# A two-layer graph network on one core: rows of the weighted sums gathered earlier into a deeper ring, weights stored in three pieces, work moved between stages

## The edit

The records of the first sort stay in one buffer from the scores on. The sums take the groups in another order: first the last two, whose rows the scores left in their ring, then 79 to 87, then 0 to 78. Nine groups are gathered while the weights are made; the sums use 15 buffers (2 kept, 7 own, 4 in the records of the second sort, 2 where the weights were made), of which 9 form the ring. The weights are stored by lines 112 to 127, 0 to 63, 64 to 111, and each piece is loaded by group as soon as it is stored. In the sort, two of eleven one-hot chunks are made by ScalarE. The omegas of the second attention are loaded with its weights, ahead of it. The table stage keeps all ten tiles of rows. The filters' hidden layer works on 52 rows in each half of the partitions. The choice of experts takes fewer instructions. The sends are divided anew.

```diff
 def sort_edges(...):
+    BY_ACT = 2
                 def tiles(out, key, o):
-                    o.link(nc.vector.tensor_scalar(out, key, float(TR), None, ALU.is_ge))
-                    for k in range(2, NT):
-                        o.link(nc.vector.scalar_tensor_tensor(out=out, in0=key, scalar=float(TR * k), in1=out,
-                                                              op0=ALU.is_ge, op1=ALU.add))
+                    o.link(nc.vector.tensor_scalar(out, key, -0.5 * (TR - 1), 1.0 / TR, ALU.add, ALU.mult))
+                    o.link(nc.vector.tensor_scalar(out, out, WHOLE, None, ALU.add))
+                    o.link(nc.vector.tensor_scalar(out, out, -WHOLE, None, ALU.add))
...
-                for k in range(NCHUNK):
+                for k in range(NCHUNK - BY_ACT):
...
+                for k in range(BY_ACT):
+                    t0 = (NCHUNK - BY_ACT + k) * W
+                    for t in range(t0, t0 + W):
+                        last = nc.scalar.activation(row_hot[:, t], m.iota_row_b[0:TR, 0:TR], ACT.Abs, scale=-1.0,
+                                                    bias=send0.recs[:, t, 1:2])
+                    last.then_inc(away_made, 1)
+                    act.wait_ge(away_made, k + 1)
+                    nc.scalar.activation(row_hot[:, t0:t0 + W], row_hot[:, t0:t0 + W], ACT.Relu, scale=-1.0,
+                                         bias=m.ones[0:TR, 0:1]).then_inc(act_hot_made, 1)
...
 def edge_scores(...):
+                    if j == 0:
+                        sp.dma_start(rows_r[:, 0, 0:START * GROUP], rows_dram[0:START * GROUP].unsqueeze(0)
+                                     .broadcast_to([TR, START * GROUP])).then_inc(first_spread, 16)
...
 class Rows:
-    NB = 5
+    OWN, SPARE, LATE = 7, 4, 2
+    KEPT = (G0 - 2, G0 - 1)
+    ORDER = KEPT + tuple(range(79, G0 - 2)) + tuple(range(79))
+    GROUPS = ((79, G0), (0, 45), (45, 79))
+    LINES = ((112, P), (0, 64), (64, 112))
+    AHEAD = 11
...
+        flat = [m.XT_all[:, b * Q * W:(b + 1) * Q * W] for b in range(2)]
+        flat += [own[:, b] for b in range(self.OWN)]
+        flat += [spare[:, b * Q * W:(b + 1) * Q * W] for b in range(self.SPARE)]
+        flat += [m.XN_all[:, b * Q * W:(b + 1) * Q * W] for b in range(self.LATE)]
+        first = len(flat)
+        ring = [2 + b for b in range(self.OWN)] + [first - 2, first - 1]
+        self.buffer_of = [i if i < first else ring[(i - first) % len(ring)] for i in range(G0)]
...
 def edge_weights(...):
-                rows.load(sp)
                 sp.wait_ge(weighed, 1)
-                sp.dma_start(weight_dram.rearrange("(p l) h -> p l h", p=P), a).then_inc(stored, 16)
+                for k, (lo, hi) in enumerate(rows.LINES):
+                    sp.dma_start(weight_dram.rearrange("(p l) h -> p l h", p=P)[lo:hi], a[lo:hi]).then_inc(stored[k], 16)
+                for k in range(len(rows.LINES)):
+                    sp.wait_ge(stored[k], 16)
+                    rows.load_weights(sp, weight_dram, k)
...
-                pool.wait_ge(rows.recs_in, 16)
-                for n in range(rows.NB):
-                    rows.gather(n)
+                for i in range(len(rows.KEPT), rows.AHEAD):
+                    rows.gather(i)
...
 def edge_sums(...):
-                for n in range(rows.NB, G0):
-                    pool.wait_ge(summed, n - rows.NB + 1)
-                    rows.gather(n)
+                for i in range(rows.AHEAD, G0):
+                    if rows.before[i] is not None:
+                        pool.wait_ge(summed, rows.before[i] + 1)
+                    rows.gather(i)
...
-                dve.wait_ge(acc_zero, 1)
...
+                    if n == 8:
+                        pe.wait_ge(bias_in, 16)
+                        nc.tensor.matmul(bias_p[:], m.ones[0:1, :], bias_r, start=True, stop=True).then_inc(bias_done, 1)
...
 def sparse_experts(...):
-                for j in range(J):
-                    o.link(nc.vector.tensor_tensor(ahead[:, j + 1], ahead[:, j],
-                                                   rank_p[0:TR, (J + j) * n_exp:(J + j + 1) * n_exp], ALU.add))
+                for e in range(n_exp):
+                    o.mark(nc.vector.tensor_tensor_scan(ahead[:, 1:J + 1, e], m.ones[0:TR, 0:J], totals[:, :, e], 0.0,
+                                                        ALU.mult, ALU.add))
...
 def collect_and_tabulate(...):
-        rows_sb = s.sb("rows", [TR, 2, D])
+        rows_sb = s.sb("rows", [TR, NT, D])
...
-                    if t >= 2:
-                        act.wait_ge(stored[t % 2], 16 * (t // 2))
...
 def first_of(...):
-    for e in range(1, out.shape[2]):
-        o.link(nc.vector.tensor_tensor(out[:, :, e], hit[:, :, e], taken, ALU.is_gt))
-        o.link(nc.vector.tensor_tensor(taken, taken, hit[:, :, e], ALU.max))
+    o.link(nc.vector.tensor_tensor(out, hit, mid(down, 1, NT), ALU.mult))
+    o.link(nc.vector.tensor_reduce(top, out, AX.X, ALU.max))
+    o.link(nc.vector.tensor_tensor(out, out, mid(top, 2, n), ALU.is_equal))
...
 def conv_edges(...):
-        f_p = s.ps("f_p")
-        h_p = s.ps("h_p")
+        h_p = s.ps("h_p", 2)
+        f_p = h_p[:, 512 + 2 * P:512 + 3 * P]
...
                 def turn(i, c, past=True):
+                    if past:
+                        pe.wait_ge(h_ln, n)
...
-                    for q in range(Q):
-                        last = nc.tensor.matmul(h_p[:, q * P:(q + 1) * P], wf1[0:Q * REC1, q], ft[:], start=True, stop=True)
+                    for j in range(2):
+                        for r in range(2):
+                            rows = slice(r * HALF, r * HALF + PAIR)
+                            last = nc.tensor.matmul(h_p[:, r * 512 + j * P:r * 512 + (j + 1) * P], wf1[rows, j], ft[rows, :],
+                                                    start=True, stop=True)
...
 def gps_kernel(...):
-            lo, mid0, mid1, hi = SENT_WHILE_RANKING, SENT_WHILE_RANKING + 10, T0 - 48, T0
+            lo, mid0, mid1, hi = SENT_WHILE_RANKING, SENT_WHILE_RANKING + 10, T0 - 55, T0
...
```

More of the change, by code:

```diff
@@ L30 @@
 PAD_ROW = 999.0
+WHOLE = 1.5 * 2.0 ** 23
 def n_groups(edges):
@@ L669, with attention @@
     LAID = 10 + NT
-def attention(nc, m, name, wq, wk, wv, wo, side, bias=None, omegas=None, held=None, filters=None):
+def attention(nc, m, name, wq, wk, wv, wo, side, bias=None, held=None, filters=None):
     with Stage(nc, name) as s:
@@ L709, in attention @@
             loads.append((bo[:], bias))
[L710 to L713, removed]
         n_loads = 16 * len(loads)
         n_q = NCH * 2
-        L1 = omegas is not None
+        L1 = held is not None
         with s.block() as block:
@@ L736, in _ @@
             def _(pe):
-                pe.wait_ge(loaded, n_loads)
+                if loads:
+                    pe.wait_ge(loaded, n_loads)
                 if held is not None:
                     pe.wait_ge(held.loaded, held.n_loads)
-                pe.wait_ge(ready, 4)
+                pe.wait_ge(ready, 3)
                 def queries(n):
@@ new lines, with __init__ @@
+    SCORES_RING = 5
+    KEPT = (G0 - 2, G0 - 1)
[3 more added lines that the diff above has]
+    AHEAD = 11
+    def __init__(self, nc, s, m, spare, XL_dram):
+        self.nc, self.XL, self.recs = nc, XL_dram, m.recs0
+        W = D + H
+        assert all(g % self.SCORES_RING == self.SCORES_RING - 2 + k for k, g in enumerate(self.KEPT))
+        own = s.sb("xl", [P, self.OWN, Q * W])
+        flat = [m.XT_all[:, b * Q * W:(b + 1) * Q * W] for b in range(2)]
+        flat += [own[:, b] for b in range(self.OWN)]
+        flat += [spare[:, b * Q * W:(b + 1) * Q * W] for b in range(self.SPARE)]
+        flat += [m.XN_all[:, b * Q * W:(b + 1) * Q * W] for b in range(self.LATE)]
+        self.buffers = [x.rearrange("p (q w) -> p q w", q=Q) for x in flat]
+        first = len(flat)
+        self.first_late = first - self.LATE
+        ring = [2 + b for b in range(self.OWN)] + [first - 2, first - 1]
+        self.buffer_of = [i if i < first else ring[(i - first) % len(ring)] for i in range(G0)]
+        self.before = [max([j for j in range(i) if self.buffer_of[j] == b], default=None)
+                       for i, b in enumerate(self.buffer_of)]
+        self.uses = [sum(self.buffer_of[j] == b for j in range(i + 1)) for i, b in enumerate(self.buffer_of)]
+        self.gathered = [None, None] + [s.pool_dma_sem(f"rows{b}") for b in range(2, first)]
+        self.wts = s.sb("wts", [P, G0, Q * H])
+        self.wts_in = [s.nc.alloc_semaphore(f"wts_in{k}") for k in range(len(self.GROUPS))]
+        self.first_of_part = {self.ORDER.index(g) if k else 0: k for k, (g, _) in enumerate(self.GROUPS)}
@@ new lines, in load_weights, with rows, gather @@
+    def load_weights(self, sp, weight_dram, k):
+        part = slice(*self.GROUPS[k])
+        by_group = weight_dram.rearrange("(g p q) h -> p g (q h)", p=P, q=Q)
+        sp.dma_start(self.wts[:, part], by_group[:, part]).then_inc(self.wts_in[k], 16)
+    def rows(self, i):
```

(13 more changed lines are left out.)

271 lines of the change are left out of this document (148 added, 123 removed).

## What the kernel has to compute

```python
# N=1250 nodes, 512 features, 8 heads; src/dst: 40000 edges
xn = layernorm(x)
x = x + gat(xn, edges + self loops) + linear_attention(xn)
x = x + moe_top1(layernorm(x))
xn = layernorm(x)
x = x + convolution(xn, edges, edge_attr) + random_feature_attention(xn)
x = x + moe_top2(layernorm(x))

# gat, the part around the change
x_l, x_r = x @ W_l, x @ W_r
alpha = einsum('ehc,hc->eh', leaky_relu(x_l[src] + x_r[dst], 0.2), att)
ea = exp(alpha - segment_max(alpha, dst)[dst])
w = ea / segment_sum(ea, dst)[dst]
out = segment_sum(w[:, :, None] * x_l[src], dst) + bias
out = elu(out) + x

# convolution: filters of each edge
h = softplus(f_ij @ Wf1 + bf1) - log(2)        # f_ij: 20 columns
W = (h @ Wf2 + bf2) * rcut_ij[:, None]
```

## The kernel as it stood

| what | us |
|---|---|
| median of 3 runs | 3976.33 |
| the profiled execution, its own time | 3979.78 |
| its span | 3978.0 |
| TensorE matmul busy | 3366.0 (85%) |
| VectorE busy | 2258.8 (57%) |
| GpSimd busy | 2042.2 (51%) |
| ScalarE busy | 1520.0 (38%) |

### Profiler output for the unedited kernel

The page is one execution under the profiler, slowest core; times in us unless marked ns, Lnnn a source line. Parts: engine busy times, 40 slices in busy tenths (PEclk is TensorE's granted clock), DMA queues, the critical chain, the costliest instruction groups (busy, mean ns, idle before and its releaser), DMA issues. The chain is left out here.

```text
span 3978.0 us, 42414 instructions
## 1 busy us (share of the span) xinstructions
PE 3366.0 (85%) x12635; PEld 1911.1 (48%) x12636; DVE 2258.8 (57%) x3331; ACT 1520.0 (38%) x4385; POOL 2042.2 (51%) x1879
## 2 busy tenths in 40 slices
PE   6888977999919989547498799999999972999994
PEld 6885433444405445334475344444444442445552
DVE  8862246999967777610323688888888842011111
ACT  0121105999920000211221577777777751000000
POOL 2867776777637777767777444444444402000002
PEclk9999988999959999769799899999999995999997
DMA  2002027888857877356311433333333306232422
GB/s 86 3 3 45 3 44 196 244 238 240 205 112 227 223 213 213 73 163 213 67 10 10 133 91 91 92 95 95 90 91 93 95 15 214 109 115 80 156 77 85
DMA packets 242728, 462.46 MB, mean 116 GB/s; under 512 B 104793, under 2 KB 115121, under 8 KB 242312
## 3 DMA queue, kind: packets, MB, share of 16 engines
q0 software_dynamic: 120000, 305.04, 29.6%
q1 hardware_dynamic: 120263, 151.20, 12.0%
q10 hardware_dynamic: 2304, 4.20, 0.3%
HBM read 410.92 MB, written 48.61 MB: 116 GB/s over the span
## 5 line engine op out<-in xcount | busy, mean ns | idle before, releaser
L2745 PE MATMUL edges_sum_p<-edges_msg,edges_hot 128*125 128x512 f32 x1408 | 618.9, 592 | 1.6 <-DVE all_XT L2613 1.6
L2553 POOL DMA_INDIRECT edges_rows_g<-T,edges_idx x352 | 436.8, 1241 | 151.9 <-issue 82.3
L170 POOL DMA_INDIRECT rec<-sent_recs,sent_place x330 | 404.1, 1225 | 193.1 <-issue 100.9
L170 POOL DMA_INDIRECT rec<-sent_recs,all_place x320 | 389.7, 1218 | 147.5 <-issue 104.8
L1441 POOL DMA_INDIRECT gat_xl<-XL,gat_recs x360 | 352.5, 979 | 186.5 <-issue 107.0
L1798 PE MATMUL sums_sum_p<-gat_xl,sums_hot 128*125 128x512 f32 x720 | 403.1, 653 | 41.8 <-issue 39.5
L2745 PEld LDWEIGHTS edges_sum_p<-edges_msg,edges_hot 128*125 128x125 f32 x1408 | 256.9, 187 | 301.2 <-issue 301.2
L2090 PE MATMUL moe_up_p<-moe_xt,moe_W 128*128 128x512 f32 (+10 forms) x1280 | 395.3, 471 | 6.7 <-DMA moe_W<-in_L_ffn_W 4.1
L2732 PE MATMUL edges_w_p<-filters_wf,edges_ht 128*128 128x512 f32 x704 | 320.3, 598 | 6.5 <-ACT edges_w_p L2681 6.5
L2090 PEld LDWEIGHTS moe_up_p<-moe_xt,moe_W 128*128 128x128 f32 x1280 | 240.0, 193 | 164.7 <-issue 90.0
L2669 ACT ACTIVATE edges_msg<-edges_msg,edges_recs 128x128 f32<-128x128 f32 x1056 | 317.7, 387 | 3.4 <-DVE edges_msg L2602 3.4
(11 more groups left out here) (478 smaller groups left out, 6347.2 us busy)
## 6 DMA issues: line engine op xcount, KB each, us to landing
moe_W<-in_L_ffn_W SPq DMA_DIRECT2D x16, 1024.0 KB, 8.6
moe_W<-in_L_ffn_w_gate SPq DMA_DIRECT2D x8, 2048.0 KB
moe_W<-in_L_ffn_w_up SPq DMA_DIRECT2D x8, 2048.0 KB
moe_W<-in_L_ffn_w_down SPq DMA_DIRECT2D x8, 2048.0 KB
scores_rows_r<-scores_rows SPq DMA_DIRECT2D x15, 750.0 KB
moe_rows<-moe_zeros SPq DMA_DIRECT2D x1, 6400.0 KB, 18.4
gat_xl<-XL,gat_recs POOLq DMA_INDIRECT x360, 3.8
edges_rows_g<-T,edges_idx POOLq DMA_INDIRECT x352, 3.6
```

The source lines that it names most:

```text
L170: self.nc.gpsimd.indirect_dma_start(out=self.dram[:, :], out_offset=IndirectOffsetOnAxis(ap=self.place[:, j:j + 1], axis=0), in_=self.recs ...
L2553: nc.gpsimd.indirect_dma_start(out=rows_g[:, b, q, :], out_offset=None, in_=table[:, :], in_offset=IndirectOffsetOnAxis(ap=idx[:, b, q:q + ...
L2745: last = nc.tensor.matmul(sum_p[0:TR, part * 512:(part + 1) * 512], hot[:, b, q], msg[:, b, q, F1 + part * 512:F1 + (part + 1) * 512], sta ...
```

## Measured

New time over old: 0.989, so faster.

The kernel after takes 3936.34 us (median of 4 runs, 3929.83 to 3939.89), the kernel before 3977.58 us (4 runs, 3975.22 to 3981.82): a ratio of 0.989, 95% interval 0.9878 to 0.9903. It is 41 us faster, about a third of the forecast gain. The profiled execution of after took 3929.83 us, its fastest, so the two profiles differ by 50 us (spans 3978.0 and 3928.0) where the medians differ by 41.

What follows compares the result with a forecast made beforehand. Most stages were taken to have their own binding engine, GpSimd's gathers for the sums and TensorE for the filters' stage; 53 + 7 + 12 + 10 + 8 - 4 + 28 = 114 us from 3976 gave 3862 us, between 3836 and 3893.

Steps and rivals of the forecast that it cites:

- the sums: Weighted sums, bound by GpSimd's gathers at 5.0 us a group: last matmul near 1581 us instead of 1638, 57 us.
- the filters' hidden layer: Edge filters in the convolution: pairs of 52 rows overlap in the array, up to 47 us, 28 taken after switching.
- the sort: Two of eleven one-hot chunks at 4 us leave VectorE, with three instructions for nine before them: 12 us gained.
- the last experts: Shorter choice chains before the last experts: 8 us gained.
- first attention: It waits for GpSimd's sends; seven fewer at 1.53 us give 10 us.
- The 18 additional sends beside the sums' tail: Behind the sums' gathers, 54 sends of 1.5 us each reach past the tail, so 53 us remain of 57.
- The second attention: Bound by its sends: 167 for 158 cost 14 us, the table stage's earlier end returns 10, net 4 us lost.
- The five sends fewer ahead of the routed rows: Fewer GpSimd sends ahead of the routed rows: 7 us gained.
- The way to slower: Halves do not overlap, the transpose stalls TensorE 1.5 us in 88 groups (132 us): near 4022 us; slower 0.02.

## Afterwards

### Why the prediction missed: the sums start no earlier, and the products next to the pairs pay for them

The forecast was 3862 us, a gain of 114; the kernel takes 3936.34, a gain of 41 by the medians and 50 between the profiles. Faster was right, the size and the range (3836 to 3893) weren't. Two terms missed by most of it: the sums (24.9 us in the profiles for 57) and the filters' hidden layer (5.0 for 28). The scores, the sort and the last experts took another 17, while the stretch from the sums to the convolution gave 4.5 more than forecast, and the tables and weights 4 that no term had.

What made the kernel faster is, in the profiles' 50 us: the sums with 25, where GpSimd has 316 gathers left to make instead of 340 (30 us less, 13 of them lost to a wait) and the last matmul comes 9.7 us behind the last of them instead of 17.5; sort and first attention with 18; the rest in small terms. What kept it from more is that the start of the sums is held back by the gathers put ahead of it, that the overlap of the halves is lost where TensorE goes into and out of them, and that TensorE's gains behind the sums fall into waits for GpSimd.

**The sums: 57 us forecast, 25 came.** The step was: eleven groups are present at the start and four buffers more are free, so GpSimd issues its 79 remaining groups without a stop from 1175 us on. That GpSimd's list of gathers sets the end of the stage was right, and 1.25 us a gather too (0.95 and 0.30 between them; the forecast's 0.27 between them was misread from 107.0 us in 360 gaps). The forecast's 1581 for the last matmul is 1175 and 396 with 10 us of tail left unsaid; 9.7 came. What failed is the start, and that there is no stop. Counted from the end of the weights' last multiply, with two more kernels that gather five groups ahead instead of nine, one with the 15 buffers of the change and one with five besides the two kept (gathers in brackets):

| us | before | after | five ahead, 15 buffers | five ahead, ring of five |
|---|---|---|---|---|
| to GpSimd's first gather of the stage | 33.1 | 32.4 | 15.2 | 35.1 |
| its gathers with their waits | 425.4 (340) | 408.9 (316) | 416.6 (332) | 415.2 (332) |
| from the last of them to the last matmul | 17.5 | 9.7 | 9.7 | 9.7 |

- The start. The nine groups gathered beside the weights push it back. From the end of the weights' last multiply to the sums' first instruction it takes 31.8 us after the change and took 17.6 before. With five groups gathered ahead in place of nine, and nothing else changed, it takes 14.6 us. With one store in place of three pieces it takes 32.2, with two of the three loads moved behind the start 31.1: neither is the cause. In the changed kernel and in these two, all with nine groups, the engines go on 10.3 to 11.4 us after GpSimd's last gather ends, and in all three 2.1 us after the last packet of the gathers. What holds them is GpSimd's DRAIN at the end of the stage. In the changed kernel the last packet is through at 1177.1 and the DRAIN at 1179.0, in the others 1.9 us lie between the two as well: it ends with the transfers in flight, not with GpSimd's instructions. With five groups it is over 6 us before the start, and the start comes 0.4 us behind SyncE's last load. The weights were ready 14.8 us earlier than before, so the sums could have started near 1165; they started at 1179.3.
- The stop. Once started, GpSimd makes 44 gathers and then waits 13.7 us for TensorE to free a buffer. The 15 buffers are there once; from then on nine of them go round, and at the eighth of these GpSimd's 23rd group needs the buffer of the 14th, whose sum ends at 1248.0. The forecast took TensorE's 4.31 us a group and GpSimd's 5.01 us as if only the slower counted from the first group on; but GpSimd starts eleven groups ahead of TensorE and may be nine ahead here, so it must stand until TensorE has caught up.
- Start and stop together, 19 us (from 1160, what 1175 is with the weights' lead) and 14 us, are about the missing 32. With five ahead and the same 15 buffers the stretch from the weights to the last matmul is 441.5 us instead of 451.0, and GpSimd waits 2.1 us: the four groups gathered in addition cost the change 9.5 us. With five ahead and a ring of five it is 460.1 us, GpSimd waiting 34.3: the deeper ring is worth 19 us, all of it in GpSimd's start (15.2 for 35.1 in the table). So of the 34.5 us that separate the kernel before from the one with five ahead, 18 are GpSimd's earlier start, 9 its shorter list (the rows of two groups are kept from the scores), and 8 the time behind its last gather, whose cause wasn't tested.

The Trainium skill, "DMA: Bandwidth & Descriptors", section "Rules for kernel authors", says of two transfers to disjoint halves of the partitions that they serialize and that one transfer is better. This case agrees: the pieces of the store, of 180, 720 and 540 KB, landed 3.3, 7.7 and 11.4 us after their issue, one store of everything in 5.7 us. It didn't matter here, as the DRAIN held the start.

**The filters' hidden layer: 28 us forecast, 5 came.** The step was: the halves of the array overlap in part, at most 47 us, less a cost of switching. They do overlap: the two products of a pair start 7 ns apart, and the layer's busy time fell from 93.9 to 63.5 us. But from its first sum to its last the stage went only from 986.5 to 981.9 us, and with the whole layer put back it took 986.5 again. The cost of switching was the mis-sized term: 19 us were allowed for it, and it took some 34. Per group the full overlap would save 0.445 us (39 us in all); 0.20 us go between the pairs, so the hidden products save 0.247 us from start to start, and the filter products ahead of them take 0.093 us longer and the sums behind them 0.099 us, 17 us over 88 groups. Each of these two is lost whole in the one product next to the pairs. The Trainium skill, "TensorEngine Tiling (Array Packing)", section "Key Properties", says that changing the tiling mode drains TensorE while tiles of one mode run in parallel; the trace agrees with both: pairs start 7 ns apart, and the 0.19 us are lost in the two products at which the form changes. Why two of the four pairs take 0.1 us more as well wasn't tested.

**Behind the sums: 4.5 us better than forecast, by parts that missed.** The 18 additional sends beside the sums' tail were forecast to cost 4 us and cost 10: the logits are done at 1664.1 us, 39.7 us earlier than before, but GpSimd's last send there ends at 1674.9 and TensorE idles 15.1 us. The second attention was forecast 4 us slower; from the experts' first matmul up to the convolution 9 us were gained. Both are the same account. From GpSimd's last gather of the sums to the convolution's first group lie all 320 sends of the second sort, 1.22 us each and 0.3 between them, and that chain took 583 us before and 571 after. With the sends dealt as before it takes 570.4: the routing comes 12.9 us earlier, the second attention 13 us later, and the convolution within 1 us of the same time. TensorE was done with the second attention 58 us earlier than before and waits 35.3 us ahead of the convolution, where it waited 20.1:

```profile
PE edges_w_p L2763 <- PEq L718: 20.1, 1, 20.1
```

```profile
PE edges_w_p L2845 <- PEq L740: 35.3, 1, 35.3
```

(waits of TensorE, before and after: who, for whom, us in total, times, longest). So the 13 us by which the new deal brings the second attention forward, and a faster attention, had no value; what had value was the lead at the last gather and the idle time of GpSimd.

**The other terms.** The first attention gained 10.2 us for 10 (seven sends fewer at 1.53 us; not tested by itself). The five sends fewer ahead of the routed rows gained 5.3 for 7; with the sends dealt as before the same stretch takes 46.3 us for 40.2. The sort gained 8.0 for 12. From the convolution's last matmul to the routing of the last experts it took 7.0 us less; 4.6 of them are the wait for the choice, forecast at 8, and the wait for the routed rows behind it grew by 5.1, which the forecast put at nothing:

```profile
PE moe_turn_p L2076 <- DMA all_XN<-moe_rows: 53.7, 1, 53.7
...
PE moe_up_p L1941 <- DVEq L1961: 12.3, 1, 12.3
```

```profile
PE moe_turn_p L2147 <- DMA all_XN<-moe_rows: 58.8, 1, 58.8
...
PE moe_up_p L2007 <- DVEq L2030: 7.7, 1, 7.7
```

(waits of TensorE behind the convolution, before and after). The scores lost 7.1 us, which no term had: TensorE stands 7.6 us for ScalarE (L1412) once, a wait that the kernel before doesn't have, and ScalarE had stood for the row numbers of the groups ahead of it:

```profile
649.23 0.72 ACT L1382 ACTIVATE scores_away<-scores_rows_r,scores_minus_row 125x512 bf16<-125x512 bf16 x1 [9.41 <-DMA scores_rows_r<-scores_rows]
```

The change has the row numbers made later, inside the groups' loop. No run puts that back alone.

The way to slower, a transpose that stalls on the logarithm in each group, didn't come: all waits of the transpose add up to 9.7 us in 88 groups (7.4 before).

### What to carry to other kernels

Work put ahead of a stage's end is in that stage: before more transfers are issued early, see when the last of them lands against the time at which the stage could be left, and give the ring depth rather than the head start. Two rates that differ, with a ring between them, need the account of the buffers from the first group on, not the slower rate times the count. When one engine has a fixed list of work between two points, only its idle time can be won there, and dealing the list anew moves the waits of the others; and a product split into halves of the array is to be counted with the products next to it, here 0.1 us for each of them.

### What the runs showed of the hardware that wasn't expected

- GpSimd's DRAIN at the end of a stage is over 1.9 us after the last packet of its 36 gathers (1177.1 and 1179.0 in the changed kernel), 1.2 us after that of 20 gathers with five groups ahead (1163.2 and 1164.4). In the kernel with one store that is 11.2 us after the last gather instruction (1175.3 and 1186.4).
- Of three loads of the weights, of 176, 720 and 544 KB, the last kept SyncE 17.8 us in the changed kernel and 3.8 us with five groups ahead; from the first one's start to the last one's end, waits included, it is 26.96 and 10.85 us. Their landing took 18.9 to 23.5 us in the changed kernel, 7.8 to 9.1 us with five ahead. The DMA engines were busy at 0.88 in that stretch, at 222 GB/s.
- A matmul of 128 by 512 right behind a pair of 52-row products, or ahead of one, loses about 0.1 us: 531 ns to the next start for 433, and 522 for 429, while their neighbours keep 429.
- A 52-row product of 128 columns shows a mean of 299 ns where a 104-row one showed 276, yet eight of them span 0.72 us instead of 1.06: the mean of one says nothing about overlap, the span from the first to the next line's start does.
- One gather that meets VectorE's multiply of 128 by 2880 takes 6.41 us instead of 0.95, before (6.40) and after alike.
